# Shifting where the moving matmul operands lie in a partition: 256 modulo 512 bytes in place of 448

### What is the reference?

```python
x = x + jnp.tanh(g_xattn[0]) * _L0_xattn_ref(ctx_512, _layernorm(x), Wq, Wk, gamma_raw)
x = x + jnp.tanh(g_ffn[0]) * _L0_ffn_ref(_layernorm(x), gate_w, w_gate, w_up, w_down,
                                         sw_gate, sw_up, sw_down, shared_gate_w)
# the feed-forward block, x of shape (4, 256, 256):
g = jnp.einsum('bsh,ehi->besi', x, w_gate)
u = jnp.einsum('bsh,ehi->besi', x, w_up)
expert_out = jnp.einsum('besi,eih->besh', silu(g) * u, w_down)
moe_out = jnp.einsum('besh,bse->bsh', expert_out, combine)      # top 2 of 8, from a softmax
sh = silu(x @ sw_gate) * (x @ sw_up)
return moe_out + (sh @ sw_down) * sigmoid(x @ shared_gate_w)
```

### What was edited?

No instruction changes. Three pads change and one is added. The part of `w_hi` and `w_lo` that holds the down weights starts 48 columns (192 bytes) earlier, and the pad at the end keeps the size of both tensors. The new pad behind `y` moves `yT_hi`, `yT_lo` and the small tensors behind them by 80 columns (320 bytes), and the smaller pad before `silu_sb` takes that back. Counted in bytes of a partition modulo 512, the moving operands of the large products go from 448 to 256, and the stationary ones stay at 0. The down weights of the shared expert's last 64 rows lie with the gate and up weights, at 0, before and after.

```diff
@@ -62,7 +62,7 @@
 CONST = C_GW + KD * CW
 WCOLS = PIECE * (len(PIECES) - 1) + 512
 RING = 5
-DOWN_PAD, END_PAD, H_PAD = 112, 16, 120
+DOWN_PAD, END_PAD, Y_PAD, H_PAD = 64, 64, 80, 40
 EARLY = 6
 QUIET = 4
 
@@ -181,6 +181,7 @@
         mv2 = sb("mv2", [P, 2, 2])
         rs2 = sb("rs2", [P, 2, 2])
         y = sb("y", [P, 2, D])
+        sb("y_pad", [P, Y_PAD])
         yT_hi = sb("yT_hi", [P, NB, 2 * NTOK], F32R)
         yT_lo = sb("yT_lo", [P, NB, 2 * NTOK], F32R)
         lg = sb("lg", [P, 2, CW])
```

### What does the profiler show before the change?

The page is one execution under the profiler, slowest core; times in us unless marked ns, Lnnn a source line. Parts: engine busy times, 40 slices in busy tenths (PEclk is TensorE's granted clock), DMA queues, the critical chain, the costliest instruction groups (busy, mean ns, idle before and its releaser), DMA issues.

```text
span 174.3 us, 3659 instructions
## 1 busy us (share of the span) xinstructions
PE 169.9 (98%) x1344; PEld 155.9 (89%) x1344; DVE 132.7 (76%) x439; ACT 75.4 (43%) x140; POOL 84.7 (49%) x92
## 2 busy tenths in 40 slices
PE   7999999999999999999999999999999999999993
PEld 2434568999999999999999999999999999999992
DVE  0599979998998798999979897999778712433452
ACT  3358925795436353432261634322433244222340
POOL 2472969799999542532225405521452124133231
PEclk9999999999999999999999999999999999999999
DMA  4995472716000000021000000200000002010001
GB/s 126 308 402 213 122 212 51 222 13 194 7 2 6 2 0 4 8 22 62 2 0 2 4 0 0 34 32 29 4 2 0 4 0 29 3 64 0 0 4 60
DMA packets 4882, 9.79 MB, mean 56 GB/s; under 512 B 480, under 2 KB 3120, under 8 KB 4864
## 3 DMA queue, kind: packets, MB, share of 16 engines
q1 hardware_dynamic: 4816, 9.47, 18.4%
q0 software_dynamic: 48, 0.08, 0.2%
HBM read 7.98 MB, written 1.05 MB: 52 GB/s over the span
## 4 chain that ended last, share of the span: by engine, by line
PE 96%; DVE 1%; issue 0%; DVEq 0%; ACT 0%
PE gate L441 27%; PE up L441 25%; PE down L472 8%; PE down L474 8%; PE down L480 8%; PE gate L505 4%; PE up L505 3%; PE down L336 1%; PE up L327 1%; PE misc L406 1%; PE misc L404 1%; PE misc L389 1%; PE misc L381 1%; PE gate L327 1%; PE misc L336 1%; PE sim_ps L480 1%
## 5 line engine op out<-in xcount | busy, mean ns | idle before, releaser
L978 POOL TENSOR_TENSOR h_lo<-h,h_hi 128x512 fp32r<-128x512 f32 (+1 forms) x36 | 42.1, 1171 | 71.7 <-ACT h_hi L638 68.3
L638 ACT ACTIVATE h_hi<-h 128x512 fp32r<-128x512 f32 (+1 forms) x32 | 19.4, 606 | 41.1 <-DVE h L856 34.8
L441 PE MATMUL gate<-yT_hi,w_hi 128*128 128x256 f32 x136 | 35.8, 286 | 0.1
L441 PE MATMUL gate<-yT_hi,w_lo 128*128 128x256 f32 x136 | 34.6, 278 | 0.0
L441 PE MATMUL up<-yT_hi,w_hi 128*128 128x256 f32 x128 | 32.5, 278 | 0.0
L441 PE MATMUL up<-yT_hi,w_lo 128*128 128x256 f32 x128 | 32.5, 278 | 0.0
L972 POOL TENSOR_TENSOR w_lo<-raw,w_hi 128x1024 fp32r<-128x1024 f32 (+1 forms) x13 | 30.0, 2317 | 5.2 <-ACT w_hi L546 4.3
L472 PE MATMUL down<-w_hi,h_hi 128*128 128x256 f32 x125 | 31.2, 280 | 0.0
L474 PE MATMUL down<-w_lo,h_hi 128*128 128x256 f32 x125 | 31.0, 278 | 0.0
L441 PE MATMUL gate<-yT_lo,w_hi 128*128 128x256 f32 x136 | 26.8, 278 | 0.0
L852 DVE TENSOR_TENSOR h<-gate,c_sb 128x512 f32<-128x512 f32 (+1 forms) x24 | 15.4, 641 | 15.0 <-ACT gate L620 14.4
(11 more groups left out here) (156 smaller groups left out, 273.1 us busy)
## 6 DMA issues: line engine op xcount, KB each, us to landing
raw<-wpack SPq DMA_DIRECT2D x12, 512.0 KB, 4.2
xs<-x SPq DMA_DIRECT2D x4, 256.0 KB, 7.0
out<-xs SPq DMA_DIRECT2D x8, 128.0 KB, 1.8
c_sb<-cT SPq DMA_DIRECT2D x4, 128.0 KB
raw<-wpack SPq DMA_DIRECT2D x1, 256.0 KB, 4.4
qk_sb<-qk_in SPq DMA_DIRECT2D x1, 192.0 KB, 6.0
qk_sb<-qk_in SPq DMA_DIRECT2D x1, 96.0 KB, 2.4
const_sb<-const POOLq DMA_DIRECT2D x1, 80.0 KB, 3.4
```

The costliest lines, as they stand in the source:

```text
L441: last = pe.matmul(banks[half][s % 2][:, q * NTOK:(q + 1) * NTOK], w[:, wk], y_part[:, g, k * NTOK:(k + 1) * NTOK], start=(y_part is yT_hi ...
L638: act.activation(h_hi[:, s % 3, 0:cols], h32[:, s % 2, 0:cols], ACT.Copy).then_inc(hhi_done, 1)
L978: pool.tensor_tensor(h_lo[:, s % 3, 0:cols], h32[:, s % 2, 0:cols], h_hi[:, s % 3, 0:cols].bitcast(F32), ALU.subtract).then_inc(hlo_done, 1)
```

### How fast was the old version?

| | before |
|---|---|
| median time of 3 runs | 174.86 us (174.58 to 175.13) |
| the profiled execution's own time | 176.08 us |
| its span | 174.3 us |
| PE busy | 169.9 us (98%), 1344 matmuls |
| PEld (weight loads) busy | 155.9 us (89%) |
| DVE, ACT, POOL busy | 132.7, 75.4, 84.7 us |
| granted TensorE clock | 1.00 of full speed |
| share of PE in the chain that ended last | 96% |

### Did it help?

Slower: a run takes 3.2% more time than it did.

| | before | after |
|---|---|---|
| median time | 175.12 us (10 runs) | 180.43 us (10 runs) |
| ratio | | 1.0315, 95% interval 1.0271 to 1.0359 |
| the profiled execution's own time, its span | 176.08, 174.3 us | 182.95, 181.2 us |
| first gate product starts | 26.85 us | 28.05 us |
| from there to the end of the last down product | 144.56 us | 150.25 us |

What follows compares the result with a forecast made beforehand. TensorE was taken to bound the kernel. Losing the slow stretches in four passes saves at most 4 x 87 x 5 ns = 1.7 us, taken as 1.4 us because one seems shorter: forecast 173.5 us, range 171.4 to 178.4.

Steps and rivals of the forecast that it cites:

- the sign: Gate, up and down products: new addresses may remove the slow stretches, saving 1.4 us; chances 0.40 faster, 0.29 slower.
- the slower of the two paces before: Some 87 of each pass's 298 products, at 117.5 ns instead of 112.5; removing it saves at most 1.7 us.
- a natural experiment: Four shared tail products, 117.54 to 118.01 us, moving weights at 0 modulo 512, take 117.5 ns like their neighbours.
- a large effect: Gate, up and down products: a big pace change from the new addresses, which the four shared tail products spoke against.
- the slower case: All 256-column products fall to the slow pace: the other 850 lose 5 ns each, about 4.3 us, giving 179.2 us.
- The floor of 108 ns: Pace floor from warm-up products, 512 columns in 216 ns; all products at it would save 5 us.

### Why was the prediction wrong?

**What held.** The prediction said that TensorE is never idle in this stage, that nothing but the addresses of its two reads changes, and that the effect is therefore a change of pace of 1,192 products of 256 columns. The traces bear that out: 98% of the span is PE before and after, the granted clock is 1.00 and 0.998 of full speed, and the start-to-start time went from 115.0 to 119.9 ns on average. It also named the way in which the time could come out slower, all products at the slow pace of 117.5 ns, with 179.2 us. The time was 180.43 us against 175.12 us, 3.15% slower (2.71% to 3.59%).

**The main cause.** At 448 bytes between the streamed and the loaded address (modulo 512) a product starts every 113.3 or 117.8 ns; at 256 bytes every 120 ns. By this the gate, up and down products took 150.25 us in place of 144.56 us. With stationary and moving operands shifted together, so that the moving ones lay at 256 but the distance stayed 448, the kernel took 176.27 us and the 120 ns pace was gone; with the moving operands back at 448 but the stationary ones shifted so that the distance was 256, it took 180.67 us at 120 ns. So the distance counts, and neither the place of the moving operand nor that of the stationary one alone. With only the stationary hidden values of the down products shifted, the down products, whose moving operand had not been touched, went to 120 ns and the kernel to 178.81 us. It is thus TensorE's own weight load that meets its stream. Which load meets which stream stays open. In that last kernel the last up product ahead of a down took 120 ns in 21 of 27 cases and the last down ahead of a gate 117 or 118 ns in 26 of 30, as if the load of the next product slowed the running stream. But where only the transposed y was shifted, and all weights lay at one place, the starts behind the first two down products still came after 120 to 122 ns, although these products streamed from the place of before.

The Trainium skill's page "TensorE: Matmul & The Clock Gate", section "Step-by-step: what each phase is for", says that the two read ports are independent and that loading the next tile's weights takes no SBUF read bandwidth from the running matmul. These runs disagree for float32r operands: moving the stationary tensors alone took the down products from 113 or 118 ns to 120 ns, so here the measurement decides. What the two reads share inside the memory was not measured.

**The step that failed: the sign.** The prediction took the slower of the two paces before (117.5 ns) for an unlucky alignment from which new addresses might free the stream, and forecast 173.5 us. But both paces occurred at the same addresses; the same matmul line ran at either. A difference at equal addresses is no evidence of what other addresses do. What sets the share of the two paces stays open: it changed after transposes and after the shared tail products, and it was different (560 starts at 115 ns or less in place of 757) when all operands were shifted together.

**The step that failed: a natural experiment misread.** The prediction used four down products whose weights already lay at distance 0 and read 117.5 ns, like their neighbours, as evidence against a large effect. Four starts read from rows of 0.01 us give a mean good to some 2.5 ns, and the neighbours were in the slow pace. To the nanosecond, in that pass the next start came 113, 120, 120 and 120 ns after each of them, and 120 and 122 ns after the two gate products behind them; the products ahead of them took 117 to 119 ns. In the second pass, where the neighbours ran at 113 and 114 ns, the four took 119, 113, 116 and 119 ns, 116.8 ns on average. A kernel with distance 0 everywhere then ran at 120 ns throughout, with the same stage length as the changed one (150.27 and 150.25 us). Read to the nanosecond, those products were a sign before the change that 448 was the better place: 14 of the 19 starts of 120 to 125 ns in that trace are theirs or those of the two products behind them.

**The size of the slower case.** It was priced with 117.5 ns for every product, so as 850 products losing 5 ns, 4.3 us. The pace found is 120 ns: 757 starts lose 6.7 ns and 398 lose 2.2 ns, 5.9 us. The range ended at 178.4 us, below the 179.2 us of the prediction's own slower case. The floor of 108 ns, taken from bfloat16 warm-up products, was not reached either: no start behind a float32r product of 256 columns came after less than 112 ns in any of these kernels.

### What carries over to other kernels?

Where TensorE is the limit and every product brings new weights, as here, read the distance from start to start, not the duration of one product, to the nanosecond, and compare it between products whose moving and stationary operands lie at different distances in a partition. The pads are then a thing to measure: among the distances tried here, 448 modulo 512 gave 115.0 ns on average, 0 and 256 gave 120 ns, a difference of 3% of this kernel, and no instruction differs. A pad that shifts only the moving or only the stationary tensors changes that distance; one in front of both keeps it.

### What did the runs show of the hardware that was not expected?

- The start-to-start time of a product of 128x128 weights and 256 float32r columns at the full granted clock of 2.4 GHz is 120.0 ns (288 cycles) at a distance of 0 or 256 bytes, and 113.3 ns (272 cycles) or 117.8 ns at 448. The Trainium skill's page "TensorE: Matmul & The Clock Gate", section "Back-to-back issue gap", gives 262 cycles for 256 columns as the gap of an isolated product, an estimate of 109 ns; no start here came that low, the least being 112 ns.
- At 448 the pace held for some 9 to 35 us in the trace of before and then changed, and the products before and after a change read at the same places and at the same granted clock. All seven changes came at the shared tail products (four) or right behind small transposes (three); why is open.
- The pace does not follow the load of other engines: with VectorE busy 86% or 39% of a stretch, the changed kernel started 170 and 169 matmuls in 20 us.
